# Order of value sums and output projection within a step of a fused adaLN, attention and mixture-of-experts block

### What is the reference?

```python
h = _layernorm(x) * (1 + ca) + sa
normed = h * rsqrt(mean(h * h) + EPS)
qkv = (normed @ W_qkv.T + b_qkv).reshape(B, S, 16, 64, 3)
scores = einsum('bqhd,bkhd->bhqk', q, k)          # causal mask
attn = softmax(scores, axis=-2)                   # over the queries
z = einsum('bhqk,bkhd->bqhd', attn, v)
x = x + ga * (z @ W_o.T + b_o)
# then layer norm, a router over 32 experts (top 6 of 2 groups of 4),
# routed, shared and anchor experts, and a second residual
```

### Which lines change?

In each step but the last, `attend` of the last step now stands in front of `project_out` of the step before last. ScalarE's copy of the next value sums to zT_hi waits in addition until the projection that reads the old contents of zT_hi has ended.

```diff
@@ def sequence(b, par) of TensorE
                     if q == last_q:
                         continue
+                    if u:
+                        attend(pe, q - 1, u - 1)
+                    elif not is_first(b):
+                        attend(pe, q - 1, QUADS - 1)
+
                     if u > 1:
                         project_out(pe, q - 2, u - 2, b)
                     elif not is_first(b):
                         project_out(pe, q - 2, u + 2, b - 1)
-
-                    if u:
-                        attend(pe, q - 1, u - 1)
-                    elif not is_first(b):
-                        attend(pe, q - 1, QUADS - 1)
@@ ScalarE
             def z_high(q):
                 act.wait_ge(z_ps, q + 1)
+                if 0 < q < last_q - 1:
+                    act.wait_ge(o_ps, q)
                 act.activation(z_home(q)[0].rearrange("p a s -> p (a s)"), z_bank(q)[:], ACT.Copy).then_inc(z_hi_done, 1)
```

### What did one profiled run look like?

How to read it: one execution, slowest core, us unless ns; L and a number is a source line. 1 busy time by engine, 2 the same in 40 slices (tenths; PEclk the granted TensorE clock), 3 DMA queues, 4 the chain that set the end, 5 groups by cost and what they waited for, 6 DMA issues and landing times.

```text
span 1412.2 us, 36932 instructions
## 1 busy us (share of the span) xinstructions
PE 1365.7 (97%) x11022; PEld 1183.6 (84%) x11022; DVE 1094.7 (78%) x4925; ACT 969.3 (69%) x3362; POOL 914.2 (65%) x1797
## 2 busy tenths in 40 slices
PE   6999999999999999999999999999999999999997
PEld 4788888888888888888778777899999999999997
DVE  4778888888888888888888887767777666666665
ACT  3998998988989989989888987344333343343342
POOL 2657767767778778778777776666654444444453
PEclk9999999999999999999999999999999999999999
DMA  7500011110111111111110102221111111111110
GB/s 189 151 28 23 25 44 23 30 40 24 38 31 24 40 29 24 39 29 24 42 28 23 39 23 45 40 53 37 42 42 36 41 37 29 36 37 33 39 35 9
DMA packets 76411, 56.51 MB, mean 40 GB/s; under 512 B 32735, under 2 KB 69954, under 8 KB 76224
## 3 DMA queue, kind: packets, MB, share of 16 engines
q1 hardware_dynamic: 65120, 35.75, 9.6%
q0 software_dynamic: 11104, 18.44, 5.6%
HBM read 37.00 MB, written 19.03 MB: 40 GB/s over the span
## 4 chain that ended last, share of the span: by engine, by line
PE 54%; DVE 18%; POOL 15%; ACT 6%; issue 5%; DMA 1%; SPq 0%; POOLq 0%; DVEq 0%
PE bank L971 12%; DVE s_sb L1958 9%; PE bank L442 9%; PE bank L444 8%; PE bank L443 8%; PE bank L959 6%; PE bank L1679 5%; ACT s_sb L1841 4%; PE bank L1698 4%; POOL token_ids L653 3%; POOL vn L1504 2%; DVE zT_lo L1944 2%; DVE hmul L1924 1%; DVE v_sb L1939 1%; POOL rstd L466 1%
## 5 line engine op out<-in xcount | busy, mean ns | idle before, releaser
L1841 ACT ACTIVATE s_sb<-s_sb,smin 128x256 f32<-128x256 f32 (+1 forms) x1024 | 454.9, 457 | 87.6 <-DVE smin L1958 87.6
L1958 DVE CUSTOM_DVE_ANT_0 s_sb<-bank,causal 128x256 f32<-128x256 f32 (+1 forms) x1024 | 296.2, 351 | 6.5 <-PE bank L1679 4.8
L1504 POOL TENSOR_TENSOR vn<-v_sb,rz 128x256 f32<-128x256 f32 x256 | 157.9, 621 | 152.0 <-DVE rz L1949 150.5
L1061 ACT ACTIVATE act_sb<-bank 128x512 f32<-128x512 f32 x138 | 82.5, 598 | 207.8 <-PE bank L444 207.7
L1679 PE MATMUL bank<-qk_sb 64*128 64x256 f32 (+1 forms) x2048 | 202.1, 337 | 11.5 <-DVE v_sb L1939 11.5
L1841 ACT ACTIVATION_READ_ACCUMULATOR s_sb<-s_sb,smin 128x1 f32 x1024 | 206.5, 202 | 0.0
L1679 PEld LDWEIGHTS bank<-qk_sb 64*128 64x128 f32 x2048 | 166.1, 187 | 47.0 <-DVE v_sb L1939 18.7
L799 POOL DMA_INDIRECT out_dram<-y_sb,ids_sb x69 | 71.9, 1042 | 201.9 <-DVE y_sb L1171 188.7
L1698 PE MATMUL bank<-s_sb,vn 128*64 128x256 f32 (+1 forms) x2048 | 195.4, 332 | 2.7 <-POOL vn L1504 2.7
L971 PE MATMUL bank<-wd,hidT 128*128 (+1 forms) x1518 | 181.3, 275 | 1.1 <-ACT hidT L1074 0.7
L442 PE MATMUL bank<-wgu_hi,hT_hi 128*128 (+1 forms) x483 | 180.6, 374 | 0.5 <-DVE prod_an L1156 0.5
(11 more groups left out here) (259 smaller groups left out, 3341.3 us busy)
## 6 DMA issues: line engine op xcount, KB each, us to landing
mod_bc<-mod_table SPq DMA_DIRECT2D x32, 192.0 KB, 3.0
mod_bc<-mod_rows SPq DMA_DIRECT2D x32, 128.0 KB, 3.0
token_rows<-hrow SPq DMA_DIRECT2D x32, 128.0 KB
token_rows<-x_all SPq DMA_DIRECT2D x32, 128.0 KB
token_rows<-mod_bc SPq DMA_DIRECT2D x32, 128.0 KB
stage<-in_L_attn_W_qkv_dram SPq DMA_DIRECT2D x1, 1536.0 KB, 8.8
token_rows<-cw SPq DMA_DIRECT2D x32, 48.0 KB, 1.7
ids_sb<-token_ids,place_sb POOLq DMA_INDIRECT x72, 2.7
```

What stands on the lines that cost most here:

```text
L1504: pool.tensor_tensor(vn[:, j % 4].rearrange("p k (h d) -> p k h d", d=DH), v_sb[:, :, j * P:(j + 1) * P].rearrange("p k (h d) -> p k h d", ...
L1841: ins = act.activation(s_sb[:, n, cols], s_sb[:, n, cols], ACT.Exp, bias=smin[:, n, k:k + 1], scale=-1.0, accum_out=zsum[:, j % 4, k, h:h ...
L1958: ins = dve.tensor_tensor_reduce(s_sb[:, n, cols], pS[j % 2 * 2 + h][:, cols], causal[:, cols], 1.0, 3e38, ALU.add, ALU.min, smin[:, n, k: ...
```

### How long did it take before?

| what | us |
|---|---|
| time, median of 3 runs | 1415.28 (1413.94 to 1415.81) |
| profiled execution, its own time | 1413.88 |
| its span | 1412.2 |
| TensorE busy | 1365.7 (97%) |
| VectorE busy | 1094.7 (78%) |
| ScalarE busy | 969.3 (69%) |
| GpSimd busy | 914.2 (65%) |

### What happened to the run time?

The edit hardly moved the run time (+0.49%).

| | before | changed |
|---|---|---|
| time, median | 1414.31 us | 1421.3 us (1420.78 to 1421.75) |
| ratio of the changed kernel to the one before | | 1.0049 (1.0038 to 1.006) |
| profiled execution, its span | 1412.2 us | 1419.6 us |
| starts of the scores, 0 to 3 of a sequence (sequences 5 to 23, median) | 5.99 + 6.87 + 6.65 + 6.68 us | 6.50 + 6.52 + 6.49 + 6.89 us |
| a sequence, the sum | 26.19 us | 26.40 us |

A forecast was written before the change was run, and what follows sets the result against it. The prediction took the attention stage to be close to bound by TensorE. It added 10 us for seams beyond the 0.45 us stop and 2 us for step 0's vn stop: 12 us, 1427 us, range 1415 to 1440.

The forecast's parts named there:

- What is computed and what comes free earlier stays the same: Whole attention step: no arithmetic is added or removed, nothing comes free earlier, and ScalarE's copy to zT_hi starts at the same point.
- The price of two more seams a step: TensorE, going into and out of full-float half-array matmuls: one more seam pair per step, 0.19 us, 0.76 us per sequence.
- The attention stage is close to bound by TensorE: Attention stage, 26.2 us a sequence of four steps: TensorE was seen stopping only once in it, for 0.45 us.
- the 0.45 us stop: TensorE before the scores of step 2, waiting for VectorE's v_sb: can absorb 0.45 of 0.76 us, leaving 0.31 us per sequence.
- Step 0's stop for vn: Second half of step 0's value sums, waiting for GpSimd's late vn: some 0.35 us, mostly in slack, so 2 us, not 11.
- The sum: Whole kernel: 10 us for seams plus 2 us for the stop for vn, 12 us slower, 1427 us.
- its first term: TensorE's added seams less the stop before step 2's scores: 0.31 us per sequence, 10 us over 32.
- its second term: The stop for GpSimd's late vn in step 0's value sums, priced at 2 us in all.

### Why the direction and the range held, and which step was off

The main cause: one loop through GpSimd and TensorE sets the length of a sequence, and its leg from the vn that step 1's value sums read to the scores of step 3 grew from 8.78 to 8.96 us. The other two legs stayed: GpSimd from its last vn of step 3 to the vn of the next step 1, 13.34 and 13.36 us, and over VectorE and ScalarE from the scores of step 3 back to GpSimd's vn, 4.08 and 4.07 us.

Before, GpSimd set the middle leg too: the routing matmul of step 2 (L622) that reads GpSimd's result (L573, `before`) started 6.35 us after that vn had started (536.71 to 543.06), 0.06 us after L573 had ended. TensorE's own path to the same matmul, over the second half of the value sums and step 2, would have taken about 5.5 us in the old order. This is an estimate: 0.76 us from the start of vn to the second half that waits for it, 0.75 us for that half, 4.00 us from the scores of step 2 to L622 where nothing waits (119.78 to 123.78). The new order puts the projection, with a change of kind, behind the vn, about 0.96 us, and the path becomes 6.48 us (540.50 to 546.98): it uses up the slack and is now the longer by 0.13 us. From L622 to the scores of step 3 another 0.05 us are added (2.43 to 2.48 us).

Over the 20 sequences in the middle the starts of the scores add up to 528.1 us instead of 524.0 us, 4.0 us more. The first four sequences, which have few such waits, added 1.6 us and the last eight, up to the last scores, 2.5 us. What stands ahead of the first scores and behind the last ones took 0.8 us less, and so the span grew by 7.4 us. With the new order in steps 1 and 2 alone the kernel had the whole loss (1420.61 us, ratio 1.0051); with it in steps 0 and 3 alone it took 1414.55 us, ratio 1.0010.

- **What is computed and what comes free earlier stays the same.** Right, as far as looked at. ScalarE's added wait, alone in the old kernel, gave 1414.39 us, a ratio of 1.0, but there it is always met at once. In the changed kernel TensorE's labelled waits for zT_lo, which VectorE makes from that copy, are 0.9 us in the whole run, as before.
- **The price of two more seams a step, forecast as 0.19 us, 0.76 us a sequence.** Right. Where the kernel before does not wait, step 0 went from 5.98 to 6.18 us, step 1 from 6.21 to 6.40, step 3 from 6.68 to 6.89, step 2 only by about 0.1 us, together about 0.7 us. The count behind it was loose: scores and value sums use different pieces of the array (64*128 and 128*64), so the change adds one change of pieces a step, at about 0.18 us. With two more than before (the projection put between the two halves of the value sums) step 0 took 0.35 us longer, with four more (both cut finer) 0.70 us. The Trainium skill, "TensorEngine Tiling (Array Packing)", Key Properties, says "Mode switching requires drain"; by that rule each of these changes costs time, and the trace agrees, with 0.18 to 0.20 us for each in steps 0, 1 and 3.
- **The attention stage is close to bound by TensorE, and the 0.45 us stop absorbs its size, so that 0.31 us a sequence, 10 us, stick out.** This step failed. The labelled 0.45 us was half of what TensorE waited. In the sequences without such waits the four steps of the kernel before took 5.98 + 6.21 + 6.39 + 6.69 = 25.3 us, against 26.2 us later: 0.9 us were waits, more than the whole 0.7 us of added work. Had TensorE's total been what counts, nothing would have been lost. What was lost is 0.19 to 0.2 us a sequence, by which the loop's leg grew. The stop for v_sb did not even set the time before: with the new order in steps 0 and 3 alone it was gone (step 1 took 6.20 us instead of 6.87), and the leg remained 8.78 us. The wait that ended last was the one before L622, for GpSimd, and it has no label. In the changed kernel the value sums of step 1 wait for vn instead, with half of these sums and the projection still to come behind it: from that vn to the scores of step 2 it was 2.12 us (536.71 to 538.83) and is 2.47 us (540.50 to 542.97), while step 2, whose waits went, gave back 0.17 us.
- **Step 0's stop for vn, forecast as 0.35 us and priced at 2 us in all.** The stop is there, 0.31 us, and costs nothing. Kept, with the new order in steps 0 and 3 alone, the kernel lost 0.1%. Taken away, by putting GpSimd's indirect DMA issues behind that vn, the kernel took 1431.05 us, since GpSimd then waited 0.25 us on its way to the vn of step 1, which came 0.30 us later in the loop. The stop that matters, of step 1, was not foreseen.
- **The sum.** 12 us forecast from two terms, 7.0 us measured. It came out near by luck: its first term sets the added work against a stop that did not decide, and with all 0.9 us of waits in place of 0.45 us this term would have been nothing and the sum its second term, 2 us. That the kernel got slower was forecast by the same reckoning, and not by the path that made it so.

One reading would have misled: the chain of waits of the changed kernel says TensorE 83%, against 54% before, and its timeline shows it without an idle gap. Yet steps 0 and 3 could be made 0.2 us shorter each, by the old order there, and the loss remained. The Trainium skill, "Perfetto Trace Analysis", Identifying the Most-Contended Engine, holds that TensorE's matmul busy share does not tell well how close it is to its limit; the trace agrees, 97% busy in both kernels, with 0.9 us of waiting in a sequence of 26.2 us before.

What is separated in part only: whether a change costs 0.18 us for the shape of the pieces or for the change between full-float and high-and-low operands. Both change together in every added seam. But where the projection stood between the halves of the value sums, wide matmuls followed the first half and scores the second. Scores are full-float as the sums are and differ from them in the pieces alone, and yet from the start of the half to the next start it was 0.80 us both times (570.17 to 570.97, 571.87 to 572.67). So for leaving the value sums the pieces are enough; whether the operands add anything at the start of the next run is open.

### What carries over to other kernels?

When an order is changed on a busy engine, don't set added work against its labelled waits. Follow the loop that closes once per iteration, leg by leg, and ask in each leg which path ends last, whether or not the profile labels a wait there, and what now stands behind the operand that arrives last: a wait is best taken as late as possible, with the work that needs no such operand in front of it. A change in a step outside the late leg may be free (0.1% here for two of the four), and the same change inside it may carry the whole loss.

### What did the runs show of the hardware?

- Each added change between array pieces (128*128, 128*64, 64*128) cost TensorE 0.18 to 0.20 us in steps 0, 1 and 3, at the upper clock; from one wide matmul to the next it is about 0.12 us. Interleaving for its own sake is dear: four more changes a step made 1465.5 us out of 1414.65 us.
- A stop inside a run of short matmuls may carry no label at all: 0.31 us are seen only in that 16 matmuls took 1.83 us instead of 1.52 us. The stop that set the loop before, in front of L622, has none either; it shows as a start that comes 0.06 us behind GpSimd's L573 in each of 19 sequences.
